# Value projections started one unit earlier, output projection moved behind the third scores, branch sums one head later

### What does this kernel compute?

```python
o1 = _attn(q, k1, v1, causal)                  # all keys, T = 512
o2 = _attn(q, ks, vs)                          # 128 selected tokens
o3 = _attn(q, kw, vw, winmask)                 # window of 128
o = g[:, 0] * o1 + g[:, 1] * o2 + g[:, 2] * o3
o = o.transpose(0, 2, 1, 3).reshape(B, T, N_HEAD * VDIM)
return o @ Wproj
```

### Which lines change?

On all engines: the value blocks are projected in the order `VORDER` (window blocks, selected block, then the four blocks that need `k1T`), two of them at each of the units 1, 2 and 3 of head 15 and three in `behind` (before: two at each of the units 2 and 3, five in `behind`). On TensorE: `project` stands behind the third scores and the first transposes of probabilities, and the query projection of head h+2 stands at unit 1 instead of unit 0; VectorE's `residual` and ScalarE's `evac_q` follow. On GpSimd: a head's `branch_sum` stands one head's preparation later.

```diff
--- before.py
+++ after.py
@@ -223,6 +223,7 @@
 
 
         VBANK = [S[0][:, 0:512], S[0][:, 512:1024], S[1][:, 0:512], S[1][:, 512:1024]]
+        VORDER = [4, 5, 6, 7, 8, 0, 1, 2, 3]
         ZT = PT[:, 7 * P:8 * P]
         TBANK = [X[0:C, :], S[0][0:C, 0:512]]
 
@@ -521,15 +522,25 @@
                         ch.link(last)
                 last.then_inc(s["comb_ready"], 1)
 
+            def prepare(b, h, hh, par, rows=None):
+
+                x = xbase(b) + h * 2
+                key(par, b, hh, x + x_index(0, "kp"))
+                query(par, b, hh, x + x_index(0, "qp"))
+                if rows is not None:
+                    normalise(rows, xn_b[:])
+                low_values(1 - par, b, hh - 1)
+
             def heads(b, rows=False):
-                with g.Fori(0, NH // 2 - 1) as hp:
-                    for par in range(2):
-                        key(par, b, hp * 2 + (par + 2), xbase(b) + hp * 4 + x_index(par, "kp"))
-                        query(par, b, hp * 2 + (par + 2), xbase(b) + hp * 4 + x_index(par, "qp"))
-                        if rows and par == 0:
-                            normalise(hp, xn_b[:])
-                        low_values(1 - par, b, hp * 2 + (par + 1))
-                        branch_sum(par, b, hp * 2 + par)
+                prepare(b, 0, 2, 0, 0 if rows else None)
+                with g.Fori(0, NH // 2 - 2) as hp:
+                    prepare(b, hp * 2 + 1, hp * 2 + 3, 1)
+                    branch_sum(0, b, hp * 2)
+                    prepare(b, hp * 2 + 2, hp * 2 + 4, 0, hp + 1 if rows else None)
+                    branch_sum(1, b, hp * 2 + 1)
+                prepare(b, NH - 3, NH - 1, 1)
+                branch_sum(0, b, NH - 4)
+                branch_sum(1, b, NH - 3)
 
             with g.Fori(0, B - 1) as b:
                 heads(b)
@@ -652,6 +663,7 @@
                     u = p * NT + t
                     if t == 0 and last < 1:
                         evac_k(p, xb + x_index(0, "kp"), H + 1)
+                    if t == 1 and last < 1:
                         evac_q(p, xb + x_index(0, "qp"), H + 1)
                     if t == 2 and last < 2:
                         high_values(1 - p, b, h + 1)
@@ -659,10 +671,10 @@
                         lead(t if last == 1 else t + 4, nxt, b * NH + NH)
                     if last < 2 or t < 3:
                         take_hi(u + 1, (t + 1) % NT, U + t + 1, rows)
-                    if nxt is not None and last == 2 and t >= 2:
-                        if t == 2:
+                    if nxt is not None and last == 2 and t >= 1:
+                        if t == 1:
                             act.wait_ge(s["v_split"], b * NH + NH)
-                        value(b + 1, (t - 2) * 2)
+                        value(b + 1, (t - 1) * 2)
                     if last < 2 or t < 1:
                         probs(u + 3, (t + 3) % NT, b, U + t + 3)
                     if last == 1 and nxt is None and t == 1:
@@ -673,12 +685,13 @@
                 e = route[0][:, b_lo * NT:b_hi * NT]
                 nc.scalar.activation(e, e, ACT.Exp).then_inc(s["rexp_out"], 1)
 
-            def value(b, i):
-                act.wait_ge(s["v_psum"], b * 9 + i + 1)
+            def value(b, j):
+                i = VORDER[j]
+                act.wait_ge(s["v_psum"], b * 9 + j + 1)
                 if i < 4:
-                    nc.scalar.activation(vall[:, i, :], VBANK[i % 4], ACT.Copy, scale=qkinv[:, 2:3]).then_inc(s["v_act"], 1)
+                    nc.scalar.activation(vall[:, i, :], VBANK[j % 4], ACT.Copy, scale=qkinv[:, 2:3]).then_inc(s["v_act"], 1)
                 else:
-                    copy(vall[:, i, :], VBANK[i % 4]).then_inc(s["v_act"], 1)
+                    copy(vall[:, i, :], VBANK[j % 4]).then_inc(s["v_act"], 1)
 
             def lead(i, nxt, H=None):
                 if i >= len(LEAD):
@@ -701,7 +714,6 @@
                     act.wait_ge(s["oT_psum"], (b - 1) * 4 + c + 1)
                     copy(oT[:, c, :], PT[:, 0:512]).then_inc(s["oT_act"], 1)
 
-                value(b, 4)
                 value(b, 6)
                 value(b, 8)
                 act.wait_ge(s["v_dve"], b * 4 + 4)
@@ -718,8 +730,8 @@
 
             for i in range(len(LEAD)):
                 lead(i, 0)
-            value(0, 0)
-            value(0, 2)
+            for j in range(0, 6, 2):
+                value(0, j)
             behind(0, 0, 0, True)
 
             def heads(b, rows=False):
@@ -1020,12 +1032,13 @@
                                 bc(coef[:].rearrange("p t k -> p (t k)").unsqueeze(2), [P, NT * 3, VD]),
                                 ALU.mult).then_inc(s["comb_done"], 1)
 
-            def value(b, i):
-                dve.wait_ge(s["v_psum"], b * 9 + i + 1)
+            def value(b, j):
+                i = VORDER[j]
+                dve.wait_ge(s["v_psum"], b * 9 + j + 1)
                 if i < 4:
-                    v.tensor_scalar(vall[:, i, :], VBANK[i % 4], qkinv[:, 2:3], None, ALU.mult).then_inc(s["v_dve"], 1)
+                    v.tensor_scalar(vall[:, i, :], VBANK[j % 4], qkinv[:, 2:3], None, ALU.mult).then_inc(s["v_dve"], 1)
                 else:
-                    v.tensor_copy(vall[:, i, :], VBANK[i % 4]).then_inc(s["v_dve"], 1)
+                    v.tensor_copy(vall[:, i, :], VBANK[j % 4]).then_inc(s["v_dve"], 1)
 
             def row_stats(i):
 
@@ -1110,10 +1123,10 @@
                         choose(0, B - 1, t, 1)
                     if nxt is None and last == 2 and t < 2:
                         choose(0, B - 1, t + 4, 1)
-                    if nxt is not None and last == 2 and t >= 2:
-                        if t == 2:
+                    if nxt is not None and last == 2 and t >= 1:
+                        if t == 1:
                             dve.wait_ge(s["v_split"], H + 1)
-                        value(b + 1, (t - 2) * 2 + 1)
+                        value(b + 1, (t - 1) * 2 + 1)
                 combine(p, b, H)
 
             def mark_selected(b):
@@ -1131,7 +1144,6 @@
                 v.tensor_tensor(hb, O[:, 0:NT * C], hb, ALU.add).then_inc(s["h_done"], 1)
 
             def behind(b, U, first):
-                value(b, 5)
                 value(b, 7)
                 if not first:
                     attended(b - 1, 1)
@@ -1139,17 +1151,17 @@
                 if not first:
                     attended(b - 1, 3)
                 maxima(1, 1, U + 1)
+                maxima(2, 2, U + 2)
+                take_lo(0, 0, U)
                 if not first:
                     residual(b - 1)
-                maxima(2, 2, U + 2)
-                take_lo(0, 0, U)
 
             split_rows(0)
             mark_selected(0)
             split_selected(0, xbase(0) + x_lead("sel"))
             split_keys(0, xbase(0) + x_lead("k1"))
-            value(0, 1)
-            value(0, 3)
+            for j in range(1, 6, 2):
+                value(0, j)
             behind(0, 0, True)
 
             def heads(b, rows=False):
@@ -1393,6 +1405,8 @@
                     u = p * NT + t
                     if last < 1 and t == 0:
                         k_proj(h + 2, xb + x_index(0, "kp"))
+                    if last < 1 and t == 1:
+                        q_proj(h + 2, xb + x_index(0, "qp"))
                     i = t if last == 1 else t + 4
                     if nxt is not None and i < len(LEAD):
                         lead(LEAD[i], b, nxt)
@@ -1401,35 +1415,34 @@
                             pe.wait_ge(s["k_turned"], H * 16 + 48)
                             pe.wait_ge(s["q_turned"], H * 16 + 48)
                         scores(u + 3, (t + 3) % NT, p if t < 1 else 1 - p, U + t + 3)
-                    if last < 1 and t == 0:
-                        q_proj(h + 2, xb + x_index(0, "qp"))
                     if last < 2 or t < 3:
                         turn_probs(u + 1, (t + 1) % NT, U + t + 1, rows)
                     if nxt is None and last == 2 and t in (1, 2):
                         hidden(0, (2 * t - 2, 2 * t - 1))
-                    if nxt is not None and last == 2 and t >= 2:
-
-                        value(b, (t - 2) * 2)
-                        value(b, (t - 2) * 2 + 1)
+                    if nxt is not None and last == 2 and t >= 1:
+
+                        value(b, (t - 1) * 2)
+                        value(b, (t - 1) * 2 + 1)
                     values(u, t, p, U + t, H)
 
-            def value(b, i):
-
-                if i >= 4 and i % 2 == 0:
-                    pe.wait_ge(s["v_act"], b * 5 + (i - 4) // 2 + 1)
-                if i >= 4 and i % 2 == 1:
-                    pe.wait_ge(s["v_dve"], b * 4 + (i - 5) // 2 + 1)
+            def value(b, j):
+
+                i = VORDER[j]
+                if j >= 4 and j % 2 == 0:
+                    pe.wait_ge(s["v_act"], b * 5 + (j - 4) // 2 + 1)
+                if j >= 4 and j % 2 == 1:
+                    pe.wait_ge(s["v_dve"], b * 4 + (j - 5) // 2 + 1)
                 if i == 0:
```

(21 more changed lines are left out.)

### What does the profiler show before the change?

The page is one execution under the profiler, slowest core; times in us unless marked ns, Lnnn a source line. Parts: engine busy times, 40 slices in busy tenths (PEclk is TensorE's granted clock), DMA queues, the critical chain, the costliest instruction groups (busy, mean ns, idle before and its releaser), DMA issues.

```text
span 1864.2 us, 64283 instructions
## 1 busy us (share of the span) xinstructions
PE 1417.9 (76%) x19368; PEld 1139.9 (61%) x19368; DVE 1474.7 (79%) x4982; ACT 1219.8 (65%) x3280; POOL 1436.9 (77%) x2126
## 2 busy tenths in 40 slices
PE   1041588888888888888888888888888888888878
PEld 0021476667776766676766677666767666767643
DVE  5738588878888788878887888788878887878745
ACT  0041377767776777767776777677767776777634
POOL 6775588868887788778877888688868887899610
PEclk9985799999999999999999999999999999999989
DMA  5110222222222222222222222222222221233200
GB/s 92 23 26 16 47 53 53 54 55 51 51 51 44 61 56 52 44 58 53 54 46 57 54 51 51 54 51 53 56 50 54 51 56 38 50 68 68 53 4 21
DMA packets 327553, 92.03 MB, mean 49 GB/s; under 512 B 321104, under 2 KB 323024, under 8 KB 327520
## 3 DMA queue, kind: packets, MB, share of 16 engines
q1 hardware_dynamic: 324448, 88.48, 24.1%
q0 software_dynamic: 3072, 3.15, 1.0%
HBM read 6.51 MB, written 1.05 MB: 4 GB/s over the span
## 4 chain that ended last, share of the span: by engine, by line
POOL 38%; DVE 21%; issue 18%; PE 10%; DMA 7%; POOLq 2%; ACT 1%; DVEq 1%; SPq 0%; ACTq 0%
DMA qh<-qparts 7%; DVE S L996 6%; POOL big L424 6%; POOL big L393 5%; DVE big L1006 5%; POOL big L423 4%; POOL kparts L459 4%; POOL qparts L448 3%; POOL kparts L456 2%; DVE negm L996 2%; POOL qparts L445 2%; POOL kk L427 2%; PE S L1336 2%; DVE coef L1015 2%; POOL kk L428 2%
## 5 line engine op out<-in xcount | busy, mean ns | idle before, releaser
L624 ACT ACTIVATE big<-S,negm 128x128 f32<-128x128 f32 (+3 forms) x1536 | 578.4, 454 | 116.9 <-DVE negm L996 116.9
L1006 DVE SCALAR_TENSOR_TENSOR big<-PT,big 128x384 f16<-128x384 f32 (+3 forms) x1024 | 477.5, 502 | 55.8 <-ACT big L636 41.1
L636 ACT ACTIVATE big<-PT 128x384 f16<-128x384 f32 (+3 forms) x1024 | 422.3, 453 | 141.1 <-PE PT L1361 107.0
L1336 PE MATMUL S<-k1T,qh 128*128 128x128 f16 (+3 forms) x1536 | 297.3, 302 | 122.6 <-DMA qh<-qparts 108.7
L996 DVE CUSTOM_DVE_ANT_0 S<-S,mask_c,unscale 128x128 f32<-128x128 f32 (+3 forms) x512 | 285.3, 557 | 129.5 <-PE S L1336 118.0
L1336 PE MATMUL S<-kh,qh 128*128 128x128 f16 (+1 forms) x3072 | 320.3, 241 | 0.0
L1383 PEld LDWEIGHTS O<-vh,big 128*128 128x128 f16 x8064 | 276.5, 96 | 22.8 <-DVE big L1018 8.6
L1383 PE MATMUL O<-vh,big 128*128 128x33 f16 x8064 | 282.8, 178 | 7.3 <-DVE big L1018 5.5
L1368 PE MATMUL PT<-cst,big 128*128 128x128 f32 x1408 | 246.9, 280 | 20.6 <-DVE big L1006 18.3
L1336 PEld LDWEIGHTS S<-kh,qh 128*128 128x128 f16 x3072 | 227.7, 99 | 56.5 <-issue 2.3
L1361 PE MATMUL PT<-cst,big 128*128 128x128 f32 x1280 | 230.3, 279 | 13.9 <-DVE big L1006 12.6
(11 more groups left out here) (295 smaller groups left out, 2449.2 us busy)
## 6 DMA issues: line engine op xcount, KB each, us to landing
lat_b<-lat_all SPq DMA_DIRECT2D x8, 448.0 KB, 3.1
qh<-qparts SPq DMA_TRANSPOSE x128, 3.0
kh<-kparts SPq DMA_TRANSPOSE x128, 3.4
xnT_all<-xnT_b SPq DMA_DIRECT2D x14, 128.0 KB, 2.5
xn_b<-xn_all SPq DMA_DIRECT2D x8, 128.0 KB, 2.8
xnT_b<-xnT_all SPq DMA_DIRECT2D x8, 128.0 KB, 2.3
out_dram<-h_all SPq DMA_DIRECT2D x8, 128.0 KB, 2.0
xn_all<-xn_b SPq DMA_DIRECT2D x7, 128.0 KB, 2.0
```

What stands on the lines that cost most here:

```text
L624: last = nc.scalar.activation(pr[par][:, lo:lo + n], S[par][:, lo:lo + n], ACT.Exp, bias=negm[par][:, k:k + 1], scale=-1.0)
L636: last = nc.scalar.activation(pT[par][:, 0, lo:lo + n], PT[:, lo:lo + n], ACT.Copy, scale=PSCALE)
L1006: v.scalar_tensor_tensor(pT[par][:, 1, lo:lo + n], PT[:, lo:lo + n], PSCALE, pT[par][:, 0, lo:lo + n], ALU.mult, ALU.subtract).then_inc(s[ ...
L1336: last = mm(z[:, lo:lo + n], qh[par][:, c, t * P:(t + 1) * P], keys[:, a, :], start=(c + a == 0), stop=(c == 1))
```

### How fast was the old version?

| | |
|---|---|
| time, median of 3 runs | 1868.04 us (1863.59 to 1869.03) |
| profiled execution, its own time | 1866.17 us |
| span of its profile | 1864.2 us |
| mean granted TensorE clock | 0.964 |
| busy PE / DVE / ACT / POOL | 1417.9 / 1474.7 / 1219.8 / 1436.9 us (76 / 79 / 65 / 77 %) |
| chain that ended last, largest shares | POOL 38%, DVE 21%, issue 18%, PE 10%, DMA 7% |

### Did it help?

Change in run time: -1.3%.

| | before | after |
|---|---|---|
| time, median (range) | 1868.53 us (1863.59 to 1869.19) | 1844.03 us (1842.28 to 1848.94) |
| ratio after / before | | 0.9874, 95% interval 0.9849 to 0.9899 |
| span of the profile | 1864.2 us | 1847.0 us |
| mean granted TensorE clock | 0.964 | 0.957 |
| busy PE / DVE / ACT / POOL | 1417.9 / 1474.7 / 1219.8 / 1436.9 us | 1430.7 / 1437.1 / 1222.9 / 1434.9 us |

Times are over all executions; some executions of any of these kernels run at a lower granted clock and take about 2% longer, and the ratios leave those out.

The account below looks back on a forecast made before the run. GpSimd was taken to pace the steady heads, leaving gains only at seven batch boundaries: 0.87 + 1.5 + 0.7 = 3.1 us each, 22 us in all, so 1868 - 22 = 1846 us, range 1833 to 1861 us.

Parts of the forecast that it names:

- between them it waits for no other engine: Steady heads: GpSimd sets the pace between branch sums 11.15 us apart, so moving query projection or branch sum cannot shorten them.
- The value blocks: Batch boundary: two window blocks, on the chain before, move into unit 1 of head 15, saving about 0.87 us.
- The output projection: Batch boundary: third scores go ahead of it, ScalarE's exponentials end sooner, GpSimd's keys come about 1.5 us earlier.
- hardly moves: Batch boundary: the key projection of head 2, ending at 610.88, stays nearly in place because the output projection remains ahead.
- Head 0's combine and one branch sum: Batch boundary: GpSimd skips that wait before preparing head 3; one sum falls into idle time at batch's end; 0.7 us.
- The warning: Looped heads: late queries make GpSimd wait half a microsecond in each of 112, costing 56 us; about 1902 us; slower 0.06.

### Why was the prediction right in its time and wrong in its reasons?

The time was forecast as 1846 us and measured as 1844.03 (ratio 0.9874, interval 0.9849 to 0.9899). The sum behind it was 3.1 us at each of seven boundaries. Two of its three terms gave no time that can be measured when tested alone, and more than half of the gain lay where the prediction had said that there could be none, in the steady heads. That the right terms also come to 3.1 us in a batch is luck.

**Main cause: GpSimd's branch sum stands one head later.** With this part alone in the kernel before, the time was 1846.29 us (ratio 0.9889, interval 0.9863 to 0.9915), which is the whole gain of the change within the intervals. Before, the sum of head h stood ahead of the key preparation of head h+3 and waited for VectorE's combine of head h. That closed a loop over two heads. From the end of the query split of head h+1 (GpSimd's last step in preparing a head) it took 11.85 us to the end of the combine of head h (transpose, scores, the units), 0.08 us to the sum, and 10.36 us through the sum, the key and query preparation to the end of the query split of head h+3: 22.29 us for two heads, 11.14 each. GpSimd's own work needs 10.99, the spacing with the sum moved alone. With the sum one head later the loop spans three heads, 7.4 us each by the same times, an estimate, and no longer binds. That gives 12 x 0.14 = 1.7 us in the steady heads of a batch, and 1.36 us more at its start: between the low values and the keys of head 3 GpSimd spent 1.85 us on waiting for head 0's combine and on its sum, and with the sum gone from there 0.51 us of waiting for keys. That is 3.1 us in each of the first seven batches, 22 us; the eighth, in which GpSimd also normalises rows, gains nothing.

**The step that failed: "between them it waits for no other engine".** It was read from a timeline without idle marks. The mark was missing because the wait was short (GpSimd idled 0.12 us ahead of the sum), not because the dependency was slack. Making GpSimd's work 0.46 us shorter in the kernel before left its steady spacing at 11.14 us, and it idled 0.58 us ahead of each sum; the time fell by about 4 us, none of it in the steady heads. The same cut with the sum one head later brought 10.99 down to 10.5 us and the time from 1846 to 1798.03 us. The Trainium skill, "Perfetto Trace Analysis", section "Optimization Strategy", says to find the gaps on the engine and which semaphore's update ends them. The trace agrees that this is where the answer was: the gap was 0.12 us, and combine's end stood 0.07 to 0.08 us ahead of the sum in every steady head.

**The value blocks (forecast 0.87 us per boundary, 6 us in all).** TensorE did come free 0.88 us earlier, but what follows, the transposes of the finished output, waits for GpSimd's branch sum of head 15; its wait grew from 0.65 to 1.53 us. With this part alone the kernel took 1868.88 us, ratio 1.0005 (0.9988 to 1.0022). The row was on the chain that was read, but a second path ended only 0.65 us later, counted from TensorE's last value block.

**The output projection (forecast 1.5 us per boundary, 10 us in all).** ScalarE was free early, as forecast, but the keys were not ready. The step that failed here: the key projection "hardly moves". TensorE's program waits at the end of the boundary for VectorE's `residual`, which needs the output projection's result, and in the kernel before, too, the key projection began 1.03 to 1.06 us after the end of `residual` (five of the first six boundaries; at the other the clock had fallen). With the output projection later, `residual` and the key projection came later with it, by 0.75 us counted from the batch's first query split: the projection ended at 610.03 us, the residual at 610.61 and the key projection began only at 611.65. GpSimd's keys came 0.6 us earlier instead of 1.5. What makes up the 1.03 us (the semaphore, the entry of the loop) wasn't isolated. Alone, this part took 1867.41 us, ratio 0.9988 (0.9975 to 1.0002): 0.26 us came off the way to head 2, and 0.91 us were lost again behind it, where GpSimd waited 1.71 us instead of 0.78 for head 0's combine. That run doesn't price the part cleanly, because its granted clock fell to 0.50 at this very place at every boundary. In the complete change, at a boundary without such a fall, 0.64 us came off the way to head 2 and 0.49 us were lost behind it, 0.15 us in all.

**Head 0's combine and one branch sum (forecast 0.7 us per boundary).** The mechanism was right and the size was off: 1.36 us with the branch sum moved alone.

**The warning (slower by queries that come a unit late, 1902 us).** GpSimd never waited for queries in a steady head. The query projection's new place did cost something, in another way: alone it made the kernel slower, 1877.26 us, ratio 1.0043 (1.0028 to 1.0058). Steady heads kept their 11.13 us, but in single heads the granted clock fell to 0.50 for about 3 us, and each such head took 0.7 to 0.9 us more, since the closed loop passes every delay on. In the complete change such falls are nearly as frequent (the clock withheld 36 us between 230 and 1790 us, 41 us with this part alone and 22 us before), but a combine that comes 1.1 us late delays the queries by only 0.3 us: the slack of a head takes up the rest. The Trainium skill, "TensorE: Matmul & The Clock Gate", section "Part 1: The HAM clock gate", gives two levels of the clock, 1.2 and 2.4 GHz, chosen by how busy the array was of late. The trace agrees with the lower level (0.50 granted), here behind a stretch with TensorE busy for 1.71 of 3 us. But the kernel before has such stretches too (1.68 of 3 us from 667.2 us on) at a granted clock of 1.00, so why the moved projection meets more falls stays open.

### What carries over to other kernels?

An engine without printed idle time can still be waiting: compare the end of the other engine's instruction with the start of the one that needs it, over many rounds. A distance that stays at the smallest one seen (0.08 us here) is a dependency that binds; one that is merely steady isn't, as the 10.9 us of the changed kernel show. Where such a loop closes over n rounds, its length divided by n is the pace, so an in-order engine's consumer instruction that moves one round later can gain more than work taken away beside the loop (here about 22 us against 4). Before pricing work moved off a chain, look at what the next instruction would wait for instead: here 0.88 us at TensorE turned into 0.88 us of waiting for GpSimd. And look at the granted clock at the place of the change before you trust a part's time.

### What did the runs show of the hardware?

GpSimd's branch sum, where its combine had long ended, started without a gap (0.05 us ahead of the printed end of the instruction before it); where it waited, it started 0.07 to 0.08 us behind the end of the VectorE instruction that released it. At a boundary TensorE's next matmul started 1.03 to 1.07 us after the end of the VectorE instruction that its program waits for there, whether TensorE stood idle for 0.3 or for 1.6 us ahead of it (first six boundaries, full clock; 0.7 us at the seventh). The granted TensorE clock fell to 0.50 for 3.4 us in single steady heads of the two kernels with the query projection moved, and at every boundary of the one with the output projection moved alone; one such fall costs a steady head 0.7 to 0.9 us where nothing takes it up, and 0.3 us where a head of slack does.
